# Alternating the products of two blocks in the experts' first layer

## What was changed

In `up(u)` the twelve products of a unit are issued in another order. Before, the three products of block 0 come first, then those of block 1, 2 and 3. After, blocks 0 and 1 take turns (0, 1, 0, 1, 0, 1), then blocks 2 and 3. The products, their operands and their number are the same, and so are the counts of the semaphores.

```diff
-                for k in range(NF):
-                    w = slice(e * F + k * P, e * F + (k + 1) * P)
-                    if u >= 1:
-                        pe.wait_ge(gelu_done, NF * (u - 1) + k + 1)
-                    mm(ps[:, k, :], w1_hi[:, w], x_hi[:, c, :], start=True, stop=False)
-                    mm(ps[:, k, :], w1_hi[:, w], x_lo[:, c, :], start=False, stop=False)
-                    mm(ps[:, k, :], w1_lo[:, w], x_hi[:, c, :], start=False, stop=True).then_inc(w1_done, 1)
+                for pair in range(0, NF, 2):
+                    both = (pair, pair + 1)
+                    w = {k: slice(e * F + k * P, e * F + (k + 1) * P) for k in both}
+                    for k in both:
+                        if u >= 1:
+                            pe.wait_ge(gelu_done, NF * (u - 1) + k + 1)
+                        mm(ps[:, k, :], w1_hi[:, w[k]], x_hi[:, c, :], start=True, stop=False)
+                    for k in both:
+                        mm(ps[:, k, :], w1_hi[:, w[k]], x_lo[:, c, :], start=False, stop=False)
+                    for k in both:
+                        mm(ps[:, k, :], w1_lo[:, w[k]], x_hi[:, c, :], start=False, stop=True).then_inc(w1_done, 1)
```

## What the kernel has to compute

```python
for r in range(R):
    flat = cur.reshape(-1, h)                      # 2048 x 128
    logits = flat @ Wg[r] + bg[r]
    vals, idx = jax.lax.top_k(logits, TOPK)        # 2 of 4 experts
    w = jax.nn.softmax(vals, axis=-1)
    cw = jnp.sum(jax.nn.one_hot(idx, E, dtype=flat.dtype) * w[..., None], axis=1)
    hmid = jax.nn.gelu(jnp.einsum('nh,ehf->enf', flat, W1) + b1[:, None, :])   # 128 -> 512
    y = jnp.einsum('enf,efh->enh', hmid, W2) + b2[:, None, :]                  # 512 -> 128
    out = jnp.einsum('ne,enh->nh', cw, y)
    cur = cur + out.reshape(b, s, h)
```

## Where the time went without the edit

| | before |
|---|---|
| time, median of 3 (lowest to highest) | 470.61 us (470.51 to 470.68) |
| the profiled execution's own time | 471.14 us |
| its span | 469.4 us |
| granted TensorE clock, mean of the span | 0.994 |
| TensorE busy | 455.6 us (97%) |
| ScalarE busy | 376.1 us (80%) |
| VectorE busy | 366.4 us (78%) |
| chain that ended last: share of TensorE | 89% |

### One profiled run, no edit

One profiled execution on the slowest core, in us unless ns is written; L12 is line 12 of the kernel. 1 busy time (PEld: TensorE's weight loads), 2 busy tenths in 40 slices (PEclk: granted clock), 3 DMA queues, 4 the chain that ended last, 5 costly groups with the idle time before them and its releaser, 6 DMA issues.

```text
span 469.4 us, 8787 instructions
## 1 busy us (share of the span) xinstructions
PE 455.6 (97%) x2844; PEld 362.6 (77%) x2844; DVE 366.4 (78%) x732; ACT 376.1 (80%) x774; POOL 68.2 (15%) x105
## 2 busy tenths in 40 slices
PE   7799999899999999999999999999999999999996
PEld 6466776778887888888888888888888888888885
DVE  5679889978888779767976787688768876887776
ACT  2779898788787969796988698869886988687883
POOL 5679757035000000000000000000000000000000
PEclk9899999999999999999999999999999999999999
DMA  5390000031020200400040004001300220023001
GB/s 161 129 256 2 10 9 15 3 134 50 1 90 2 90 2 0 182 1 1 3 179 1 0 4 179 0 1 41 142 0 0 80 103 1 1 83 121 22 2 45
DMA packets 12941, 25.19 MB, mean 54 GB/s; under 512 B 4864, under 2 KB 8544, under 8 KB 10848
## 3 DMA queue, kind: packets, MB, share of 16 engines
q1 hardware_dynamic: 8960, 21.32, 13.1%
q0 software_dynamic: 2592, 2.10, 2.6%
q10 hardware_dynamic: 1344, 1.22, 0.9%
HBM read 22.82 MB, written 1.18 MB: 51 GB/s over the span
## 4 chain that ended last, share of the span: by engine, by line
PE 89%; ACT 4%; DVE 3%; issue 2%; DMA 1%; SPq 0%; ACTq 0%; DVEq 0%
PE ps L1356 12%; PE ps L1343 12%; PE ps L1358 12%; PE ps L1357 12%; PE ps L1345 12%; PE ps L1344 12%; PE ps L1233 4%; PE ps L1219 2%; ACT prob L687 2%; PE ps L1253 2%; PE ps L1259 2%; DMA ctxT<-in_ctx_dram 1%; PE ps L1206 1%; PE ps L1266 1%; PE ps L1309 1%
## 5 line engine op out<-in xcount | busy, mean ns | idle before, releaser
L925 DVE TENSOR_TENSOR h_lo<-g_sb,h_hi 128x512 fp32r<-128x512 f32 x256 | 170.1, 688 | 75.4 <-ACT h_hi L793 75.4
L786 ACT ACTIVATE g_sb<-ps,cols 128x512 f32<-128x512 f32 x256 | 174.7, 694 | 34.9 <-PE ps L1345 34.4
L793 ACT ACTIVATE h_hi<-g_sb 128x512 fp32r<-128x512 f32 x256 | 155.9, 640 | 0.0
L1356 PE MATMUL ps<-h_hi,w_hi 128*128 128x512 f32 x252 | 101.6, 403 | 0.0
L1343 PE MATMUL ps<-x_hi,w_hi 128*128 128x512 f32 x256 | 101.2, 395 | 0.0
L1345 PE MATMUL ps<-x_hi,w_lo 128*128 128x512 f32 x256 | 100.1, 391 | 0.0
L1344 PE MATMUL ps<-x_lo,w_hi 128*128 128x512 f32 x256 | 99.7, 389 | 0.0
L1358 PE MATMUL ps<-h_hi,w_lo 128*128 128x512 f32 x252 | 99.7, 396 | 0.0
L1357 PE MATMUL ps<-h_lo,w_hi 128*128 128x512 f32 x252 | 99.4, 394 | 0.0
L1345 PEld LDWEIGHTS ps<-x_hi,w_lo 128*128 128x128 f32 x256 | 48.0, 188 | 11.5
L1344 PEld LDWEIGHTS ps<-x_lo,w_hi 128*128 128x128 f32 x256 | 48.1, 188 | 10.9
(11 more groups left out here) (125 smaller groups left out, 415.0 us busy)
## 6 DMA issues: line engine op xcount, KB each, us to landing
cwb_even<-cw_rows SPq DMA_DIRECT2D x8, 1024.0 KB, 5.2
cwb_odd<-cw_rows SPq DMA_DIRECT2D x8, 1024.0 KB, 4.8
w_hi<-in_L_ffn_W_dram POOLq DMA_DIRECT2D x2, 1024.0 KB, 13.4
w_in<-in_L_ffn_W_dram SPq DMA_DIRECT2D x1, 1024.0 KB, 5.8
x_sb<-in_x_dram ACTq DMA_DIRECT2D x3, 256.0 KB, 5.5
out_dram<-xn SPq DMA_DIRECT2D x3, 256.0 KB, 2.5
ctxT<-in_ctx_dram ACTq DMA_DIRECT2D x3, 115.5 KB, 4.6
v_st<-v_sb SPq DMA_DIRECT2D x16, 19.2 KB
```

The lines of the kernel that those rows point to most:

```text
L786: nc.scalar.activation(g_sb[:, k, :], ps[:, k, :], ACT.Gelu_apprx_tanh, bias=b1_c[:, e * NF + k:e * NF + k + 1]).then_inc(gelu_done, 1)
L793: nc.scalar.activation(h_hi[:, u % 2, k, :], g_sb[:, k, :], ACT.Copy).then_inc(hi_done, 1)
L925: nc.vector.tensor_tensor(h_lo[:, u % 2, k, :], g_sb[:, k, :], h_hi[:, u % 2, k, :].bitcast(F32), ALU.subtract).then_inc(lo_done, 1)
L1356: mm(yb, w2_hi[:, w], hh, start=k == 0, stop=False)
```

## Expected

The prediction took TensorE to bound the expert stage. It added 2.2 us of stalls, 0.46 for the `cw` wait and 0.46 at the end, 3.1 us in sum, to 470.6 us: 473.7 us, range 470.8 to 475.2.

## Measured

The edit cost 0.75% of the run time.

| | before | after |
|---|---|---|
| median of 4 runs (lowest to highest) | 470.64 us (470.51 to 470.88) | 474.03 us (473.25 to 474.50) |
| profiled execution, its span | 471.14 us, 469.4 us | 474.04 us, 472.3 us |
| granted TensorE clock, mean of the span | 0.994 | 0.995 |
| chain that ended last: TensorE | 89% | 73% |

The ratio is 1.0075, with a 95% interval of 1.0060 to 1.0089: the kernel is 3.4 us slower by the medians (2.8 to 4.2 us by the interval).

The account below looks back on a forecast made before the run.

Parts of the forecast that it names:

- a wait for the router's weights: TensorE's existing 0.33 us wait for `cw`, at the end of a router's chain, was to grow by 0.46 us.
- 0.46 us at the end: The last contrib on VectorE, which releases the last half, and the kernel's end were to move by 0.46 us.
- A change of bank buys nothing.: In the expert stage's products: entering another bank costs no visible extra (15.4% against 15.1% and 15.2%), so no gain from alternating.
- The delay of block 0 passes through in full, 0.46 us.: Ahead of a router: block 0, complete 0.46 us later, delays h_lo, the router and the next gelus by about 0.46.
- A stall of 0.36 us, six times, 2.2 us.: Behind six routers: TensorE reaches block 3 at 406.50, its gelu ends at 406.86; 0.36 us each, 2.2 us in all.
- In an ordinary unit TensorE never waits.: In units not behind a router: ScalarE just waits longer or shorter for block 0, at no cost to TensorE.
- The strongest way to the other side: Rival: alternating products follow faster; 4 ns on each of 768 is 3.1 us, 8 ns gives about 467.5; faster had 0.11.

## Looking back

### Why the prediction came out right, and which terms were off

The prediction said 473.7 us, slower by 3.1 us; measured were 474.03 us, slower by 3.4 us. Its terms were 2.2 us for six stalls of TensorE, 0.46 us for a wait for the router's weights and 0.46 us at the end.

**The main cause.** TensorE, which had run without a gap there, now stands 0.42 us behind each of six routers, because the first product into PSUM bank 3 is issued two products earlier than before while the gelu that empties this bank comes later. The time from one router's `th` (its one step on ScalarE) to the next grew from 45.68 to 46.11 us, 2.56 us in six. It takes both halves: with only blocks 0 and 1 alternating the period stayed at 45.68 us, with only blocks 2 and 3 it was 45.81 us, and with both, in just 12 of the 64 units, it was 46.10 us and the kernel took 473.36 us beside 470.78 us.

**"A change of bank buys nothing."** This held. Before, the product that entered another bank had 15.4% of the chain, those that stayed 15.1% and 15.2%. Two products that alternate between banks take 0.46 us, as two in one bank do: after the change, an ordinary `up` of twelve products ran from 401.46 to 404.22 us, 2.76 us, and before from 399.33 to 402.08 us, 2.75 us. With the alternation in all units but eight the ratio was 1.0008 (0.9989 to 1.0027), and between two routers the changed kernel fell back no further (it lay 0.75 to 0.77 us behind the old one from the first of the six to the second), so the alternation itself neither gains nor costs anything that was measurable. The Trainium skill, page "TensorE: Matmul & The Clock Gate", section "Step-by-step: what each phase is for", says that the drain of one matmul overlaps the fill of the next, so that in a stream each costs about its number of columns. The trace agrees: the rows of products last 0.39 us and start about 0.23 us apart, in one bank as across two. The figure of the Trainium skill there, 215.7 ns for 512 columns, lies below the 0.229 to 0.230 us here (twelve products in 2.75 and 2.76 us), with a granted clock of 1.00 (the 2.4 GHz level) in that stretch and a weight load ahead of every product; no run here shows what the rest is.

**"The delay of block 0 passes through in full, 0.46 us."** This was too large. Block 0 is finished two products, 0.46 us, later, but block 1 is still finished at the sixth product. Before, the second gelu had to wait a little for it: the first two gelus took 1.38 us. Now block 1 is ready one product behind block 0, and they take 1.27 us. So 0.46 - 0.11 = 0.35 us of delay go on to the router. Its `th` started 3.49 us behind the first product of the `up` in front of it before (402.82 - 399.33) and 3.85 us after (405.31 - 401.46), 0.36 us later. The small terms show the same: 0.32 us at the wait for the router's weights (`cw`) and 0.33 to 0.36 us at the end, where the prediction had 0.46 each.

**"A stall of 0.36 us, six times, 2.2 us."** Measured 0.42 us, 2.56 us. The estimate let the product start when the gelu ends; the trace has 0.17 us between the two (408.88 to 409.05 us): 0.05 until the load of its weights starts, 0.12 more until the product. With it the sum closes: 0.35 of delay, and 0.07 that the earlier place alone lacks (406.40 + 0.17 - 406.50), is 0.42 us (before the change the gelu behind a router ended at 406.40 us, and the new order wants bank 3 at 406.50). The two errors, 0.11 too much and 0.17 too little, nearly cancelled in each stall; and the stalls came out 0.36 us dearer, the two small terms 0.24 us cheaper. So the total was close in part by luck.

**"In an ordinary unit TensorE never waits."** This held. In the ordinary units ScalarE takes the delay out of time in which it waits anyway: its waits for a finished block grew from 34.4 to 40.9 us, and the period between routers grew by no more than the stall explains. With the old order put back only ahead of the routers, ahead of the one wait for `cw` and in the last unit, the period was 45.76 us, 0.07 us over that of before, which is the missing margin.

**The strongest way to the other side**, products that follow each other faster on alternating banks, to 467.5 us, did not come: twelve took 2.76 us after and 2.75 us before.

### What to carry to other kernels

An order of issue that keeps every product the same still moves two times per block: when its bank must be free, and when its result is there. Check both against the place in the loop where the reader runs latest, here the unit after a router, not against the average unit: 0.46 us was hidden in most units and cost 0.42 us in six. Add to a releaser's end the time that the waiting engine takes to start, for a product here 0.17 us with the load of its weights, before a margin is called enough. And look first whether what an order is meant to hide exists: if the product that changes bank is no cheaper than the others in the old trace, alternating has nothing to win.

### What the runs showed that was not expected

- TensorE's stall is missing from its own list of waits, and a merged row of the timeline (1.03 us for two products instead of 0.63) and the wait of its weight load (3.4 us, six times) are where it shows.
- Between the end of a gelu and the start of the product that waited for it lay 0.17 us in one kernel and 0.16 us in another (407.81 to 407.97).
- The start of the expert stage, which no kernel touches, lay between 93.80 and 95.51 us in the six profiled executions. That is half of the cost of the change, so differences of spans below 1 us say little. The period between repeated landmarks inside one trace is far steadier: it was 45.68 us in two different kernels, and the five periods of a kernel lay within 0.04 us of each other in each of the six.
- Counted from the start of the expert stage to the end of the span, the changed kernel took 3.2 us more than the 374.8 us of before, with blocks 0 and 1 alone 0.6, with blocks 2 and 3 alone 0.6, with the old order ahead of the routers 0.4, and with the alternation in 12 units alone 2.5. With blocks 2 and 3 alone six times 0.13 would be 0.8 us; 0.2 us of that was won back once, before the third unit, for a reason that no run shows.
